# A two-layer transformer kernel: front inputs stored by partition, tables loaded through ScalarE's queue, two feed-forward loads queued later, first output folds in other PSUM banks

**Profile.** One profiled execution on the slowest core, in us unless ns is written; L12 is line 12 of the kernel. 1 busy time (PEld: TensorE's weight loads), 2 busy tenths in 40 slices (PEclk: granted clock), 3 DMA queues, 4 the chain that ended last, 5 costly groups with the idle time before them and its releaser, 6 DMA issues.

```text
span 316.9 us, 4847 instructions; the slowest of 8 cores (308.9 to 316.9 us)
## 1 busy us (share of the span) xinstructions
PE 271.3 (86%) x1617; PEld 202.9 (64%) x1617; DVE 200.8 (63%) x529; ACT 163.7 (52%) x406; POOL 130.8 (41%) x118
## 2 busy tenths in 40 slices
PE   0688998677879999998998888998887999999983
PEld 0577898664848778685674565465666965645462
DVE  0202569975559999998692348865766348933564
ACT  1012343766677575654746317787782313787320
POOL 0000021867394554625414016676774305980001
PEclk9997997985999999999999999999998996999998
DMA  5999999992715695954910005910000593000001
GB/s 157 275 204 300 186 303 328 272 309 53 257 23 167 189 238 139 309 83 171 267 69 0 2 0 154 305 59 0 2 0 0 118 147 38 5 4 0 2 0 66
DMA packets 27428, 41.21 MB, mean 130 GB/s; under 512 B 3621, under 2 KB 14918, under 8 KB 27276
## 3 DMA queue, kind: packets, MB, share of 16 engines
q1 hardware_dynamic: 27404, 40.91, 47.1%
HBM read 37.92 MB, written 0.56 MB: 121 GB/s over the span
## 4 chain that ended last, share of the span: by engine, by line
PE 44%; DVE 22%; ACT 13%; issue 8%; POOL 5%; SPq 4%; DMA 3%; DVEq 0%; POOLq 0%; ACTq 0%
PE PS L512 4%; DVE gmax L1592 4%; ACT prob L1027 3%; DMA nib_par<-in_nib_par 3%; PE PS L788 2%; PE PS L720 2%; PE PS L395 2%; PE PS L468 2%; PE PS L458 2%; PE PS L525 2%; PE PS L422 2%; PE PS L773 2%; PE PS L540 2%; DVE prob L1436 2%; DVE acc L1352 2%
## 5 line engine op out<-in xcount | busy, mean ns | idle before, releaser
L1744 POOL TENSOR_TENSOR prob<-prob,rsum 128x512 f32<-128x512 f32 (+1 forms) x16 | 25.5, 1596 | 32.6 <-DVE rsum L1443 32.2
L1027 ACT ACTIVATE prob<-prob,nmax 128x128 f32<-128x128 f32 (+1 forms) x64 | 28.3, 444 | 14.2 <-DVE nmax L1436 14.2
L512 PE MATMUL PS<-kT,qT 128*128 128x128 f32 (+1 forms) x128 | 26.2, 351 | 1.8 <-POOL qT L1735 1.3
L512 PEld LDWEIGHTS PS<-kT,qT 128*128 128x128 f32 x128 | 20.6, 203 | 10.9 <-issue 8.7
L1735 POOL TENSOR_TENSOR qT<-r 64x512 f32<-64x512 f32 x16 | 20.4, 1275 | 13.7 <-DVE r L1424 12.5
L648 PE MATMUL PS<-x1h,ints 128*128 128x256 f16 x88 | 20.8, 275 | 5.1 <-ACT half L1090 2.5
L1035 ACT ACTIVATE pT<-PS 128x512 f32<-128x512 f32 (+1 forms) x16 | 12.9, 809 | 21.7 <-PE PS L525 21.7
L1592 DVE TENSOR_REDUCE gmax<-PS 128x2 f32<-128x512 f32 x32 | 19.7, 681 | 4.3 <-PE PS L748 4.2
L1700 POOL TENSOR_TENSOR rstd<-stat,minus_half 128x1 f32<-128x1 f32 x8 | 4.4, 552 | 41.8 <-DVE stat L1326 41.7
L649 PE MATMUL PS<-x1l,ints 128*128 128x256 f16 x88 | 20.6, 273 | 0.0
L1777 POOL TENSOR_TENSOR Wdl<-wtmp,Wdh 128x512 fp32r<-128x512 f32 x11 | 14.1, 1280 | 14.2 <-ACT Wdh L1079 14.2
(11 more groups left out here) (211 smaller groups left out, 790.1 us busy)
## 6 DMA issues: line engine op xcount, KB each, us to landing
wt_o<-in_o_w SPq DMA_DIRECT2D x8, 1024.0 KB, 9.8
zrep<-zeros SPq DMA_DIRECT2D x11, 384.0 KB, 8.5
ints<-in_qpack SPq DMA_DIRECT2D x11, 384.0 KB, 9.8
wq_i<-in_wq_i SPq DMA_DIRECT2D x4, 1024.0 KB, 11.1
wt_qn<-in_qnT SPq DMA_DIRECT2D x8, 512.0 KB, 8.2
wt_pe<-in_q_pe_w SPq DMA_DIRECT2D x8, 256.0 KB, 12.7
gsc<-in_gsc SPq DMA_DIRECT2D x1, 1408.0 KB, 11.8
wt_k<-in_wkT SPq DMA_DIRECT2D x8, 128.0 KB, 8.9
```

The costliest lines, as they stand in the source:

```text
L512: m = pe.matmul(bank[:, h, 0:nk], qT[c % 3][:, h, j * P:(j + 1) * P], keys, start=True, stop=True)
L1027: ins = act.activation(p, p, ACT.Exp, bias=nmax[i % 3][:, h:h + 1], scale=-1.0, accum_out=psum_[i % 3][:, h:h + 1])
L1744: pool.tensor_tensor(p, p, rsum[i % 3][:].unsqueeze(2).broadcast_to([P, HC, nk]), ALU.mult).then_inc(sem("prob"), 1)
```

**Old kernel.**

| quantity | value |
|---|---|
| time, median of 3 | 320.17 us (319.57 to 321.16) |
| profiled execution | 318.49 us |
| span of its slowest core (308.9 to 316.9 over the cores) | 316.9 us |
| TensorE matmul busy | 271.3 us, 86% |
| VectorE busy | 200.8 us, 63% |
| ScalarE busy | 163.7 us, 52% |
| GpSimd busy | 130.8 us, 41% |
| HBM read | 37.92 MB |
| granted TensorE clock, mean of the slowest core | 0.953 |

**Computes.**

```python
q_lat = rmsnorm(x @ q_a_w, q_a_norm_w)
q_nope, q_pe = split(q_lat @ q_b_w)                 # 32 heads, 128 + 64
ckv = x @ kv_a_w                                    # 64 latent, 64 rotated
k_nope, v = split(rmsnorm(kv_lat, kv_a_norm_w) @ kv_b_w)
scores = (q_nope @ k_nope.T + rope(q_pe) @ rope(k_pe).T) * QKD ** -0.5
iq, ik = x @ idx_wq_w, x @ idx_wk_w                 # 16 index heads of 128
iw = x @ idx_weights_w * IDX_H ** -0.5
idx = sum_n(iw[n] * relu(iq[n] @ ik.T)) * IDX_D ** -0.5
mask = topk_mask(where(causal, idx, -inf), 128) & causal
x = layernorm(x + softmax(where(mask, scores, -inf)) @ v @ o_w)
x = layernorm(x + ffn_4bit(x)); x = layernorm(x + grouped_attention(x))
x = layernorm(x + lora_linear(x))
```

**Modification.** The index inputs are stored in memory so that each partition's data is contiguous, and the index keys' weights are joined with the head weights in one tensor. The causal table, both rotation tables and the shift table become one tensor. The joined weights and the tables are issued by ScalarE. The latents wait for their weights alone, the transposes for the tables. Unpacking of the zero points moves behind the first latents on VectorE. Feed-forward units 3 and 4 are issued in the attention stage. The first two output folds go to banks 6 and 1, the first of them ahead of the first scores, and two runs of matmuls (9 and 8) with unused results are added at the start of attention.

```diff
+EARLY_UNITS = 3
-TABLES = 10 * 16
+TABLES = 6 * 16
...
-    wk_i = sb(idx, "wk_i", [P, KT, ID])
-    ww_i = sb(idx, "ww_i", [P, KT, IH])
-    wq_i = sb(idx, "wq_i", [P, KT, IH * ID])
+    wkw_i = sb(idx, "wkw_i", [P, KT, ID + IH])
+    wk_i, ww_i = wkw_i[:, :, 0:ID], wkw_i[:, :, ID:ID + IH]
+    wq_i = sb(idx, "wq_i", [P, 4, KT, 4 * ID])
...
     def fold_o_bank(c, p):
         i = 2 * c + p + 1
-        return OB if i == 1 else SPARE if i % 2 else QB
+        if i <= 2:
+            return (PTB, ACCB + 1)[i - 1]
+        return SPARE if i % 2 else QB
...
     def tensor_index():
-        pe.wait_ge(sem("wk_i"), 32)
+        pe.wait_ge(sem("front"), 32)
...
         def latents(t):
             b, j = divmod(t, 2)
             if t == 0:
-                pe.wait_ge(sem("tables"), TABLES)
+                pe.wait_ge(sem("a1w"), 16)
...
         def latents_T(t):
             pe.wait_ge(sem("lat_kv"), t + 1)
+            pe.wait_ge(sem("tables"), TABLES)
...
-            if u == AHEAD_Q + 1:
-                pe.wait_ge(sem("fold_o"), 1)
-            if u > AHEAD_Q + 1 and u % 2 == 0:
+            if u == AHEAD_Q + 3:
+                pe.wait_ge(sem("fold_o"), 2)
+            if u > AHEAD_Q + 2 and u % 2 == 0:
                 pe.wait_ge(sem("fold_o"), u - AHEAD_Q)
...
         def fold_o(i):
             c, p = divmod(i - 1, 2)
-            if i == 1:
-                tensor_fold_o(c, p, [(sem("q_abs"), AHEAD_Q), (sem("q_turned"), AHEAD_Q)])
+            if i <= 2:
+                tensor_fold_o(c, p, [(sem("fold_q"), 2)])
...
+        latents = qh0[:].rearrange("p a n -> p (a n)")
+        tensor_occupy(9, PS[:, SB_ + 1, 0:S], qh0[:, 0, :], latents)
         for u in range(AHEAD_Q):
             q_project(u)
             if u == 1:
                 tensor_fold_q(2, (sem("latT"), NT))
+                tensor_occupy(8, PS[:, SB_ + 1, 0:S], qh0[:, 0, :], latents)
         for i in range(N + 5):
...
-            if fold_o_first(i):
+            if i == 0:
+                fold_o(1)
+            elif i > 1 and fold_o_first(i):
                 fold_o(i)
...
+        act.dma_start(wkw_i[:], a["wkw_i"]).then_inc(sem("front"), 16)
+        act.dma_start(ident[:], a["ident"]).then_inc(sem("tables"), 16)
+        act.dma_start(tabs[:], a["tabs"]).then_inc(sem("tables"), 16)
+        act.dma_start(wq_b[:], a["q_norm"].partition_broadcast(P)).then_inc(sem("tables"), 16)
+        act.dma_start(wkv_b[:], a["kv_norm"].partition_broadcast(P)).then_inc(sem("tables"), 16)
+        act.dma_start(qrope[KVR:P], a["q_rope"]).then_inc(sem("tables"), 16)
+        act.dma_start(mask0[:], a["mask0"]).then_inc(sem("tables"), 16)
         queries(0)
         queries(1)
...
-            if i == 0 or i % 2 and 3 < c + 3 < NC:
-                scalar_fold_q(max(c, 0) + 3)
-                scalar_fold_pe(max(c, 0) + 3)
-            if fold_o_first(i):
+            if i % 2 and c + 3 < NC:
+                scalar_fold_q(c + 3)
+                scalar_fold_pe(c + 3)
+            if i == 0:
+                scalar_fold_o(0, 0)
+                q_latent(AHEAD_Q)
+            elif i > 1 and fold_o_first(i):
                 scalar_fold_o(c, (i - 1) % 2)
...
-        unpack_zeros()
         keys(0)
         latents(0)
         weigh(0, 0)
         latents_T(0)
+        unpack_zeros()
...
-            if i % 2 and 3 < c + 3 < NC:
+            if i % 2 and c + 3 < NC:
                 vector_fold_q(c + 3)
...
-            if i == 0:
-                vector_fold_q(QRING)
...
         load_xT(0)
         load_wq_i(0)
+        load_wq_i(1)
+        sync.dma_start(a1w[:], a["a1w"]).then_inc(sem("a1w"), 16)
+        load_wq_i(2)
         sync.dma_start(zraw[:], a["zrep"]).then_inc(sem("zraw"), 16)
         sync.dma_start(zsh[:], a["zsh"].partition_broadcast(UNITS)).then_inc(sem("zraw"), 16)
...
+        load_wq_i(3)
+        sync_fold_q(0)
+        sync_fold_q(1)
         sync.wait_ge(sem("z_step"), 3)
         sync.dma_start(zeros_dram, z16[:]).then_inc(sem("zeros"), 16)
-        load_wq_i(3)
-        for c in range(QRING):
-            sync_fold_q(c)
+        sync_fold_q(2)
         sync_unit(0)
         sync.dma_start(X[:], a["x"].rearrange("(t p) n -> p t n", p=P)).then_inc(sem("x"), 16)
-        for m in range(1, ZRING):
+        for m in range(1, EARLY_UNITS):
             sync_unit(m)
...
     def sync_attention():
+        sync_fold_o(0)
         sync_fold_q(3)
-        sync_fold_o(0)
+        sync_fold_o(1)
+        sync_unit(3)
         sync_fold_q(4)
-        sync_fold_o(1)
+        sync_unit(4)
         sync_fold_q(5)
+        sync_fold_o(2)
         sync_fold_q(6)
-        sync_fold_o(2)
         sync_fold_q(7)
...
+    def by_partition(w):
+        return w.reshape(KT, P, -1).transpose(1, 0, 2)
+    arrays["xT"] = by_partition(x[0].T)
+    arrays["wkw_i"] = by_partition(np.concatenate([g["L0_attn_idx_wk_w"], g["L0_attn_idx_weights_w"]], axis=1))
+    arrays["wq_i"] = g["L0_attn_idx_wq_w"].reshape(KT, P, 4, 4 * ID).transpose(2, 1, 0, 3)
```

More of the change, by code:

```diff
@@ L62 @@
 QRING = 3
-TABLES = 10 * 16
+TABLES = 6 * 16
+TAB_CAUSAL, TAB_COS, TAB_SIN, TAB_NIBBLE, TAB_N = 0, S, S + 2 * ROPE, S + 4 * ROPE, S + 4 * ROPE + 2
 HALF = QR - P
@@ L115, in build_in @@
     ints = sb(ctx, "ints", [P, FM, 3, 512], F16)
-    nib_par = sb(ctx, "nib_par", [P, 2], I32)
     gsc = sb(ctx, "gsc", [P, FM, D], F16)
@@ L127, in build_in @@
     mask0 = sb(attn, "mask0", [P, P], BF16)
-    causal1 = sb(attn, "causal1", [P, S])
+    tabs = sb(attn, "tabs", [P, TAB_N])
+    causal1 = tabs[:, TAB_CAUSAL:TAB_COS]
+    nib_par = tabs[:, TAB_NIBBLE:TAB_N].bitcast(I32)
     accs = [sb(attn, f"acc{i}", [P, S]) for i in range(B)]
     top8 = sb(attn, "top8", [P, 8])
-    rc = sb(attn, "rc", [P, 2, ROPE])
-    rs = sb(attn, "rs", [P, 2, ROPE])
+    rc, rs = (tabs[:, first:first + 2 * ROPE].rearrange("p (j n) -> p j n", j=2) for first in (TAB_COS, TAB_SIN))
     qrope = sb(attn, "qrope", [P, 2, S])
@@ L375, in tensor_index @@
     def tensor_index():
-        pe.wait_ge(sem("wk_i"), 32)
+        pe.wait_ge(sem("front"), 32)
         def keys(b):
-            pe.wait_ge(sem(f"xT{b % 2}"), 16 * (b // 2 + 1))
             for k in range(KT):
@@ L395, in queries @@
                     m = pe.matmul(PS[:, 1 + n % 2, h * P:(h + 1) * P],
-                                  wq_i[:, k, (4 * g + h) * ID:(4 * g + h + 1) * ID], XT[b % 2][:, k, P:S],
+                                  wq_i[:, g, k, h * ID:(h + 1) * ID], XT[b % 2][:, k, P:S],
                                   start=(k == 0), stop=(k == KT - 1))
@@ L520, in p_transpose @@
                 pe.wait_ge(sem("pT"), i)
+            else:
+                pe.wait_ge(sem("fold_o"), 1)
             if j and i < N - 1:
@@ L1063, in scalar_attention @@
                 exps(i)
-            if i + AHEAD_Q < N:
+            if 0 < i < N - AHEAD_Q:
                 q_latent(i + AHEAD_Q)
@@ L1299, in topk_steps @@
             if n == 0:
-                dve.scalar_tensor_tensor(acc, acc, float(ID ** -0.5), causal1[:], ALU.mult, ALU.add).then_inc(sem("topk"), 1)
+                dve.scalar_tensor_tensor(acc, acc, float(ID ** -0.5), causal1, ALU.mult, ALU.add).then_inc(sem("topk"), 1)
             elif n == TOPK_STEPS - 1:
@@ L1843, in gpsimd_program @@
         gpsimd_gqa()
-    xT_view = rows_of(a["xT"])
     out_view = out.rearrange("(t p) n -> p t n", p=P)
@@ L1883, in load_xT, with load_wq_i @@
                 sync.wait_ge(sem("a1"), 2 * (b - 2) + 2)
-            sync.dma_start(XT[b % 2][:], xT_view[:, :, b * S:(b + 1) * S]).then_inc(sem(f"xT{b % 2}"), 16)
+            sync.dma_start(XT[b % 2][:], a["xT"]).then_inc(sem("front"), 16)
+        def load_wq_i(g):
+            sync.dma_start(wq_i[:, g], a["wq_i"][g]).then_inc(sem(f"wq_i{g}"), 16)
         load_xT(0)
-        sync.dma_start(wk_i[:], rows_of(a["wk_i"])).then_inc(sem("wk_i"), 16)
-        sync.dma_start(ww_i[:], rows_of(a["ww_i"])).then_inc(sem("wk_i"), 16)
@@ L1891, in load_wq_i @@
-        def load_wq_i(g):
-            sync.dma_start(wq_i[:, :, g * 512:(g + 1) * 512],
-                           rows_of(a["wq_i"])[:, :, g * 512:(g + 1) * 512]).then_inc(sem(f"wq_i{g}"), 16)
         load_wq_i(0)
+        load_wq_i(1)
+        sync.dma_start(a1w[:], a["a1w"]).then_inc(sem("a1w"), 16)
+        load_wq_i(2)
         sync.dma_start(zraw[:], a["zrep"]).then_inc(sem("zraw"), 16)
         sync.dma_start(zsh[:], a["zsh"].partition_broadcast(UNITS)).then_inc(sem("zraw"), 16)
-        load_wq_i(1)
@@ L2023 @@
     arrays["x"] = x[0]
-    arrays["xT"] = x[0].T
-    arrays["wk_i"] = g["L0_attn_idx_wk_w"]
-    arrays["ww_i"] = g["L0_attn_idx_weights_w"]
-    arrays["wq_i"] = g["L0_attn_idx_wq_w"]
+    def by_partition(w):
[3 more added lines that the diff above has]
+    arrays["wq_i"] = g["L0_attn_idx_wq_w"].reshape(KT, P, 4, 4 * ID).transpose(2, 1, 0, 3)
     turn = np.concatenate([np.arange(0, ROPE, 2), np.arange(1, ROPE, 2)])
     kv_a = g["L0_attn_kv_a_w"]
```

(13 more changed lines are left out.)

**Forecast.** In the first 80 us the chain of waits was taken to run through loads, then TensorE. Index stage 6.5 us (of 7.5) plus start of attention 2 us gave 8.5 us, from 320.17 to 311.7 us, range 307.5 to 316.5 us.

**After the run.** The edit saved 1.3% of the run time.

The changed kernel takes 316.19 us (median of 4, 315.82 to 316.39) where the kernel before, run beside it, takes 320.39 us. The ratio is 0.9873, with a 95% interval of 0.9837 to 0.9908, so the change saves about 4.2 us. The forecast was 8.5 us. On another chip, later, the ratio was 0.9889 (0.9845 to 0.9932).

The account below looks back on a forecast made before the run.

Parts of the forecast that it names:

- 6.5 us to the early loads: Index stage: savings on keys, first latents' wait and slow first latents sum to 7.5 us, of which 6.5 us counted.
- The keys 3.8 us earlier: Start of index stage: head weights, joined to key weights and issued by ScalarE, land at about 6.8 us, not 10.62 us.
- The wait before the first latents goes, as they no longer wait for the tables: Index stage: TensorE's 2.24 us wait goes, as the latents' weights come ahead of the third query group.
- The idle 2.24 us and the slow first latents, 1.5 us: Index stage: 2.24 us wait goes; first latents took 3.96 us, second 2.42 us, so another 1.5 us may come back.
- Contention and the unpacking of the zero points, taken as 1 us together: Index stage: 7.5 us counted as 6.5, since more loads compete early and unpacking stands between VectorE's sums.
- The start of attention, 2 us: Start of attention: idle banks remove TensorE's 3.66 us and VectorE's 1.97 us waits for the first output fold; 2 us counted.
- The way to the other side, a late first output fold: Ahead of first scores: late output fold weights stall TensorE's queue, time near 322.5 us; chance of slower 0.03.
- Later stages shift whole: Behind the first 80 us: nothing is removed, later stages shift whole and take the same or slightly more time.

Follow-up runs that it names:

- the best kernel: Changed kernel with the six table loads in SyncE's queue and feed-forward units 0 to 2 and X issued later: 313.13 us, ratio 0.9828 to the kernel before.

**Why the prediction was half right.**

**The main cause.** The forecast gave 6.5 us to the early loads and 2 us to the start of attention; 4.2 us came, most of it from the start of attention. That part alone took 2.3 us off 319.21 us (ratio 0.9928, 0.9892 to 0.9964). The early loads alone left the time where it was (1.0004, 0.9971 to 1.0037), though the mean of the core spans fell by 1.3 us. Two things are missing.

The larger one is the size. With the six small tables back in SyncE's queue and 2.8 MB of feed-forward units and residual input issued later, both hindrances that the runs found are gone, and still the index sum closes only 3.4 us earlier (43.56 us in place of 46.95 us), not 6.5 us, and the kernel is 5.7 us faster than before (0.9828), not 8.5 us.

The smaller one is what the changed kernel gives up of these 3.4 us. Its tables, moved to ScalarE's queue, reached VectorE no sooner than they were used before (28.13 and 26.89 us in two executions, 26.99 us before). Over five executions of kernels with the tables there, beside long rows in the other queue, the sum closed at 44.5 to 46.5 us, 45.7 us in the mean. And where the index stage did end sooner, TensorE waited for the weights of the next folds, which stand behind the 2.8 MB. With the tables back in SyncE's queue alone the ratio was 0.9867, with the 2.8 MB issued later alone 0.9884, with both 0.9828, beside 0.9889 for the changed kernel. The intervals of these ratios overlap; of the mean core spans (310.6, 311.5 and 309.6 us, beside 311.4 us) only the one with both is clearly apart from the changed kernel's.

**The keys 3.8 us earlier: right.** They started at 6.56 us in the mean in place of 10.21 us.

**The wait before the first latents goes, as they no longer wait for the tables: this step failed.** The latents were freed, and the tables were still needed about 3.5 us behind their start, by VectorE, for what the transposes wait for. The forecast never asked when the tables would land in their new queue. The 32 KB mask took 22.4 to 25.2 us there, 6.7 to 8.8 us before. Shorter packets in the other queue brought it down to 11.3 to 16.9 us. The wait moved from the latents to the transposes: 2.37 us on the slowest core of the changed kernel.

**The idle 2.24 us and the slow first latents, 1.5 us: mis-sized, and this is the larger part of the miss.** They were read from the slowest core. Two other cores idled 0.42 and 0.61 us at that place, the five others not at all, and the first latents took 2.32 to 2.42 us on all seven, not 3.96 us. The slowest core's span was 316.9 us, and a core without that pause took 316.0 us, so at most 0.9 us of the time hung on it. The mean start of the latents moved from 23.52 to 20.32 us, no more than the keys did.

**Contention and the unpacking of the zero points, taken as 1 us together: the first too small, the second no cause.** Contention showed as the late tables and, 10 to 20 us behind the index stage, as load waits of TensorE: between 45 and 80 us 0.06 us before, 1.25 us in the changed kernel, 2.89 us with the early loads alone. Such waits cost less than their sum, since TensorE would in part have waited there for something else. From the closed sum to the mask, kernels with the new start of attention took 28.2 us without load waits, 28.3 to 28.7 us with 0.7 to 1.4 us of them, and 29.0 and 29.4 us with 2.0 and 2.3 us. The unpacking stands between VectorE's sums in the best kernel too. There the way from the start of the latents to the closed sum took 23.1 us on six of eight cores, just what it took on five of eight cores before; the two others waited for query weights.

**The start of attention, 2 us: right.** From the closed sum to the mask the mean fell from 30.04 to 28.26 us. TensorE waited 4.0 to 5.6 us for the split output folds on every core before and on none after, and the wait of VectorE for the output fold is gone from its place.

**The way to the other side, a late first output fold: it occurred, small.** TensorE stood up to 2.2 us for its weights in the changed kernel's profile, 0.7 us in the mean of the cores. It did not turn the gain.

**Later stages shift whole: right.** From the mask to the end of the mean span the kernel before takes 237.0 us, the changed one 237.4 us, the one with both mendings 237.1 us.

What stays open: the added matmuls raise the granted clock from 45 to 60 us from 0.849 to 0.974, and their worth in time is inside the intervals. Which piece of the start of attention (banks, order, places of the loads) brings its 2.3 us was not taken apart. And no run shows why the early loads alone shorten the mean core span by 1.3 us and not the slowest core's.

**What to carry to other kernels.**

Size a wait by its mean over the cores, and by how far the next slowest core lies below, not by the slowest core's row. When a wait is taken off one instruction, follow the awaited data to its next reader and ask when it lands in its new place; in this kernel a second queue on busy DMA engines was no fast lane for small loads. Where the DMA engines are busy from the first microsecond, a faster stage runs into the next load, so look at what is issued ahead of the load that the next stage needs first. When two hindrances stand in series, take both away before calling either harmless.

**What the runs showed of the hardware.**

With two queues at work, the load of 32 KB in the second took 25.2 us from issue to landing beside rows of 8 KB in the first, and 16.9 us beside the same bytes in rows of 2 KB, each on its slowest core (22.4 to 25.2 us and 11.3 to 16.9 us over the cores). The short rows had a price: beside them the latents' weights, in the first queue, landed after 20.7 us, beside the long ones after 16.5 us.

TensorE's clock fell behind some pauses and not behind others. Behind 2.37 us of idleness eight head-score matmuls took 3.24 us, with the granted clock at half from 31.5 to 34.8 us, and 1.89 us at full clock where no pause stood before them, with the tables moved. But in the second execution of the changed kernel a pause of 2.20 us at the same place left the clock at 1.00, and so did one of 2.71 us with the early loads alone. A pause of this length can cost the clock and need not.
